# A two-layer graph network: the node table ahead of the keys, its store in two halves, two counts on VectorE, one group of gathers ahead of the key rows

## The chip, the cores and the metric

One core of a Trainium2 chip runs the whole kernel in one launch. The metric is the device time in microseconds; the median of three runs is shown, and beside it one execution that the hardware profiler recorded. TensorE does the matrix products, VectorE and ScalarE the elementwise work, GpSimd (POOL in the profile) issues the gathers, SyncE (SP) most of the plain DMAs.

## The reference

There are 6250 nodes with 64 features and 200,000 edges, sorted by destination. The first layer is a relational convolution with 32 edge types over 4 basis matrices, the second a residual block of two mean-aggregating convolutions:

```
h = max(layernorm(x), 0)
msg[e] = sum_b (h[src[e]] @ weight[b]) * w_comp[etype[e], b] * edge_weight[e]
x = x + relu(segment_sum(msg, dst) + bias)
h = max(layernorm(x), 0)
conv(v, Wl, b, Wr) = (segment_sum(v[src], dst) / max(count, 1)) @ Wl + b + v @ Wr
x = x + conv(relu(conv(h, W1_l, b1, W1_r)), W2_l, b2, W2_r)
```

## The kernel before, in words

The edges are cut into tiles of 128, four tiles to a group, eight groups to a step; 49 steps make 392 groups. The kernel has three stages.

**Preparation** (up to about 93 us). Edges are loaded as 128 rows by 13 blocks by 128. VectorE turns destinations and sources into floats and takes the smallest and largest destination of each tile; TensorE transposes these bounds into `tiles_t`, which SP stores to `tiles_dram` and loads back, spread over all partitions, as `tile_high`. Three strands then run side by side:

- *The node table.* VectorE computes layer norm and ReLU of x (lines 855 to 884; `xc` is the result, `norm_mid` the centred rows, `halves` are columns 0 to 24 and 25 to 48, XH = 25); ScalarE squares the halves (line 657) and takes the root (line 661). ScalarE's queue stores `xc` to `tables[0]` (lines 667 and 669, the second for the last 106 nodes). This is the table that the gathers read.
- *The keys.* For each edge two numbers, by which the second layer's windows are found, are made by two VectorE instructions (lines 868 and 870) and stored by SP to `keys_dram` (line 420, 1.66 MB).
- *The window starts.* For each of the 784 windows (WP = 112 partitions by WC = 7) the kernel counts how many tiles end below the window's first destination: seven counts over `tile_high`, on ScalarE as the sum of signs (line 672), which line 898 turns from a sum of signs into a count. The counts (`tile_cnt_i`) are the indices by which POOL gathers 7 key rows (line 597); VectorE counts in those (line 950), and the window starts go through DRAM to SP's registers.

**The loop** (about 93 to 2040 us). For each group POOL issues four indirect gathers of 128 table rows (`gather_group`, line 582) into one of eight buffers; before a group it waits for the group's indices (`idx`, a ScalarE copy, line 649) and until the buffer's last user is done (`mm_done`). VectorE makes one-hot matrices and weights, TensorE multiplies; beside them the window matrices of the second layer are built, read by ScalarE and stored.

**The dense stage** (about 2040 us to the end) runs the second layer from the stored matrices on TensorE at full clock.

Each engine works in the order in which its program is written, and waits at semaphores; the order is written out by hand. On POOL this order is: wait for the table and `tiles_stored`; `KEYS_AFTER` = 2 groups of gathers; wait for the counts and the stored keys; 7 key rows; the rest of the first 8 groups; then the loop over the other 48 steps. On SP it is: `tiles_dram` store and the load of `tile_high`, the keys store, the tile bounds (`meta_dram`) and their loads, the first edge types, and the tile rows (line 432); then the window starts.

The lines on which the order around the change rests (POOL, then ScalarE):

```
            for u in range(KEYS_AFTER):
                gather_group(0, idx_ready, 0, u)
            pool.wait_ge(tile_cnt_ready, 1)
            pool.wait_ge(keys_stored, 16)
...
            for c in range(WC):
                if c == 3:
                    act.wait_ge(table_rows_ready, 1)
```

Of the kernel before, what the change touches and what calls it, by code (L numbers as in the profile page):

```python
# [6 lines left out]
def gnn_kernel(nc, x, src, dst, etype, weight_e, w_basis, w_comp, bias,  # L7
# [22 lines left out]
    ALU, ACT, AX = mybir.AluOpType, mybir.ActivationFunctionType, mybir.AxisListType.X  # L30

    P = 128
# [16 lines left out]
    TALL = BLK * P  # L49
    NBLK = -(-N // P)  # L50
# [2 lines left out]
    XMAX = -(-N // WIN)  # L53
    XN = N // P
    XREST = N - XN * P
    KEYS_AFTER = 2
    XH = (XN + 2) // 2
    ST = U * TPG
    PAD = 1_000_000
# [6 lines left out]
    WP, WC = 112, NW // 112  # L66
# [14 lines left out]
    tables = [nc.dram_tensor(f"table{k}", (N, D), f32).ap() for k in range(3)]  # L81
# [10 lines left out]
    with ExitStack() as ctx:  # L92
# [3 lines left out]
        def sem(name):  # L96
            return ctx.enter_context(nc.semaphore(name))
# [11 lines left out]
        dst_rows_f, src_rows_f = edge_rows_f[:, 0, :, :], edge_rows_f[:, 1, :, :]  # L109

        arena_cols = sb("arena_cols", [P, a_words], f32)
# [17 lines left out]
        thr = sb("thr", [P, 3, WC], f32)  # L129
        tile_cnt = sb("tile_cnt", [P, WC], f32)  # L130
# [45 lines left out]
        keys_all = arena_coef[:, 0:2 * TALL].rearrange("p (b e k) -> p b e k", e=SUB, k=2)  # L176
# [4 lines left out]
        tile_high = arena_win[:, NW:NW + TALL]  # L181
# [6 lines left out]
        norm_mid = arena_rows[:, 0:NBLK * D].rearrange("p (j d) -> p j d", d=D)  # L188
# [23 lines left out]
        xc = sb("xc", [P, NBLK, D], f32)  # L212
# [60 lines left out]
        keys_ready = sem("keys_ready")  # L273
# [5 lines left out]
        tile_high_back = sem("tile_high_back")  # L279
# [5 lines left out]
        tile_signs = sem("tile_signs")  # L285
# [12 lines left out]
        var_ready = sem("var_ready")  # L298
        std_ready = sem("std_ready")
        table_rows_ready = sem("table_rows_ready")  # L300
        table_stored = sem("table_stored")

        idx_ready = sem("idx_ready")
# [240 lines left out]
        @block.gpsimd  # L544
        def _(pool):
            pool.memset(no_type[:, :], -1).then_inc(pool_consts, 1)
            pool.memset(neg_exact[:, :], -float(EXACT)).then_inc(pool_consts, 1)
            pool.memset(ones[:, :], 1.0).then_inc(pool_consts, 1)
            pool.memset(eps[:, :], EPS).then_inc(pool_consts, 1)
            pool.iota(nodes_i[:, :], [[P, STEPS - 2]], base=P, channel_multiplier=0).then_inc(pool_consts, 1)  # L550
            pool.iota(iota_i[:, :], [[1, WIN]], base=0, channel_multiplier=0).then_inc(pool_consts, 1)
            pool.iota(rel_i[:, :], [[0, 1]], base=0, channel_multiplier=1).then_inc(pool_consts, 1)
            pool.iota(shift_i[:, :], [[-WIN, XMAX]], base=-WIN, channel_multiplier=0).then_inc(pool_consts, 1)
            pool.iota(thr_i[:, :], [[WD, WC]], base=0, channel_multiplier=WD * WC).then_inc(pool_consts, 1)
            pool.iota(wbase_i[:, :], [[WCOL, NW]], base=0, channel_multiplier=0).then_inc(pool_consts, 1)
            pool.iota(iota_l_i[:, :], [[1, P]], base=0, channel_multiplier=0).then_inc(pool_consts, 1)
            pool.iota(iota_w_i[:, :], [[1, NBLK], [NBLK, WD]], base=0, channel_multiplier=0).then_inc(pool_consts, 1)
            pool.memset(ident[:, :], 0.0).then_inc(pool_consts, 1)
            pool.memset(from_parts[:, :], 0.0).then_inc(pool_consts, 1)
            pool.wait_ge(pool_consts, 14)  # L560
            pool.affine_select(out=ident[:, :], in_=ident[:, :], compare_op=ALU.not_equal, fill=1.0, base=0,
                               pattern=[[-1, P]], channel_multiplier=1).then_inc(pool_consts, 1)

            for n, (base, wide) in enumerate(((0, HID + 1), (-(HID + 1), HID), (-(2 * HID + 1), HID))):
                if n:
                    pool.wait_ge(from_parts_step, n)
                ins = pool.affine_select(out=from_parts[:, 0:wide], in_=from_parts[:, 0:wide],
                                         compare_op=ALU.not_equal, fill=1.0, base=base,
                                         pattern=[[-1, wide]], channel_multiplier=1)
                ins.then_inc(from_parts_step if n < 2 else pool_consts, 1)  # L570
            pool.memset(faults[:, :], 0.0).then_inc(pool_consts, 1)
            pool.memset(acc[:, 1, :], 0.0).then_inc(pool_consts, 1)

            pool.wait_ge(table_stored, 32)
            pool.wait_ge(tiles_stored, 32)

            def gather_group(k, ready, it, u):
                pool.wait_ge(ready, it * U + (GROUPS * max(k - 1, 0) + u + 1))
                pool.wait_ge(mm_done, it * U + (GROUPS * k + u + 1))
                pool.sem_inc(gathers_begun, 1)  # L580
                for t in range(TPG):
                    pool.indirect_dma_start(  # L582
                        rows[:, u, t, :], None, tables[k],
                        bass.IndirectOffsetOnAxis(ap=idx[:, u, t:t + 1].bitcast(u32), axis=0),
                    ).then_inc(gathered[u], 16)

            def gathers(k, ready):
                with pool.Fori(0, STEPS) as it:
                    for u in range(U):
                        gather_group(k, ready, it, u)  # L590
# [6 lines that stand above are left out]
                pool.indirect_dma_start(  # L597
                    key_rows[:, c, :], None, keys_dram,
                    bass.IndirectOffsetOnAxis(ap=tile_cnt_i[0:WP, c:c + 1].bitcast(u32), axis=0),
                ).then_inc(key_rows_in, 16)  # L600
            for u in range(KEYS_AFTER, U):
                gather_group(0, idx_ready, 0, u)
            with pool.Fori(1, STEPS) as it:
                for u in range(U):
                    gather_group(0, idx_ready, it, u)
            pool.wait_ge(fault_known, 1)
            fault = pool.value_load(fault_i[0:1, 0:1], min_val=0, max_val=1)
            with pool.If(fault > 0):
                for k in (1, 2):
                    pool.wait_ge(table_stored, 32 * k + 32)  # L610
                    gathers(k, idx_ready_sage)
            pool.nop()

        @block.scalar
        def _(act):
# [45 lines left out]
            act.activation(stat[:, 3, 0:NBLK], stat[:, 2, 0:NBLK], ACT.Sqrt).then_inc(std_ready, 1)  # L661
            act.wait_ge(thr_ready, 1)
            act.wait_ge(tile_high_back, 16)
            for c in range(WC):
                if c == 3:
                    act.wait_ge(table_rows_ready, 1)
                    act.dma_start(tables[0][0:P * XN, :].rearrange("(p j) d -> p j d", p=P),
                                  xc[:, 0:XN, :]).then_inc(table_stored, 16)
                    act.dma_start(tables[0][P * XN:N, :], xc[0:XREST, XN, :]).then_inc(table_stored, 16)
                if c:  # L670
                    act.wait_ge(tile_signs, c)
                act.activation(scratch, tile_high, ACT.Sign, bias=thr[:, 2, c:c + 1], scale=-1.0,
                               accum_out=tile_cnt[:, c:c + 1]).then_inc(tile_signs, 1)
# [119 lines left out]
        def _(dve):  # L793
# [10 lines left out]
            link = chain(dve_step)  # L804
# [55 lines left out]
            for js in halves:  # L860
# [4 lines left out]
            tr = ps[0:BLK, 6, 0:3 * P].rearrange("b (k n) -> b k n", k=3)  # L865
            link(dve.tensor_copy(tiles_t[:, :, :], tr[:, 0:2, :]))
            dve.nop().then_inc(tiles_ready, 1)
            dve.scalar_tensor_tensor(out=keys_all[:, :, :, 0], in0=dst_rows_f, scalar=float(NBLK), in1=blk_of,
                                     op0=ALU.mult, op1=ALU.add)
            link(dve.scalar_tensor_tensor(out=keys_all[:, :, :, 1], in0=blk_of, scalar=-float(P), in1=src_rows_f,  # L870
                                          op0=ALU.mult, op1=ALU.add))
            dve.nop().then_inc(keys_ready, 1)

            for h, js in enumerate(halves):
                dve.wait_ge(squared, h + 1)
# [3 lines left out]
            link(dve.reciprocal(st[:, 1, :], st[:, 3, :]))  # L879
            scale = st[:, 1, :].unsqueeze(2).to_broadcast([P, NBLK, D])  # L880
            dve.wait_ge(mid_ready, 2)
            link(dve.scalar_tensor_tensor(out=xc[:, 0:NBLK, :], in0=norm_mid, scalar=0.0, in1=scale,
                                          op0=ALU.max, op1=ALU.mult))
            dve.nop().then_inc(table_rows_ready, 1)

            by_group = tr.rearrange("b k (g t) -> b k g t", t=TPG)
            dve.tensor_reduce(low_high_t[:, 0, :], by_group[:, 0, :, :], axis=AX, op=ALU.min)
# [6 lines left out]
            link(dve.tensor_copy(meta_t[:, :, :], low_high_t[:, :, :]))  # L894
            dve.nop().then_inc(meta_ready, 1)

            dve.wait_ge(tile_signs, WC)
            link(dve.tensor_scalar(tile_cnt[:, :], tile_cnt[:, :], 0.5, TALL / 2, ALU.mult, ALU.add))
            link(dve.tensor_copy(tile_cnt_i[:, :], tile_cnt[:, :]))
            dve.nop().then_inc(tile_cnt_ready, 1)  # L900

# [59 lines left out]
            link(dve.tensor_scalar(lens, lens, float(P * WVIS), None, ALU.is_gt, ALU.add, accum_out=faults[32:33, 3:4]))  # L961
            link(dve.tensor_scalar(faults[32:33, 4:5], starts[:, NW - 1:NW], float(E - P * WVIS), None, ALU.is_lt))
            dve.wait_ge(keys_stored, 16)
            dve.wait_ge(table_stored, 32)
            dve.wait_ge(parts_ready, 1)
            dve.wait_ge(s_consts, CONST_DMAS)

# [695 lines left out]
```

## Time and profile before

| | |
|---|---|
| Median of three runs | 2331.36 us (2325.47, 2331.36, 2331.76) |
| Profiled execution: its time | 2332.34 us |
| Profiled execution: span from first to last instruction | 2330.4 us |
| Busy: PE, PE weight load, DVE, ACT, POOL | 71%, 47%, 76%, 43%, 65% |
| Mean granted TensorE clock | 0.748 of full |
| POOL's gathers (line 582) | 1568, mean 957 ns, 1500.3 us busy |

Times are microseconds from the span's start. PE is TensorE, DVE VectorE, ACT ScalarE; SPq and ACTq are the DMA issues of SyncE and ScalarE. L582 is line 582 of the kernel. The span is shorter than the execution's own time by what lies around it (1.94 us). In a row of a timeline stand the start, the duration (with xN, of N instructions in a row together), engine, line, operation, output<-input, and in brackets the idle time before it and what ended that.

### The profile page before, as it was taken

The numbers are of one execution on the slowest core, as the hardware profiler recorded it, in microseconds if no ns is written. First come the engines' busy times: TensorE is split into PE (matmuls) and PEld (weight loads), VectorE is DVE, ScalarE is ACT, GpSimd is POOL, SyncE is SP. The second block draws the span as 40 slices with busy tenths as digits, with TensorE's granted clock in tenths as the row PEclk, the third lists the DMA queues.
The fourth block names the chain that finished last, engine by engine and source line by source line (L and its number), as shares of the span: only waits on it lengthen the run. The fifth ranks groups of instructions, "written<-read, shape, count | busy, mean of one in ns | idle before, by whom it ended". The sixth has DMA issues, their size and how long they took to land.

```text
span 2330.4 us, 64619 instructions
## 1 busy us (share of the span) xinstructions
PE 1646.7 (71%) x16490; PEld 1094.2 (47%) x16491; DVE 1781.2 (76%) x7264; ACT 994.8 (43%) x3223; POOL 1517.4 (65%) x1599
## 2 busy tenths in 40 slices
PE   1367676767676767767676777676666777679999
PEld 1244454444444444445444444454444445456665
DVE  7689898988888888888888879888887988833200
ACT  4245454544454545444454545444444544411000
POOL 3777777777777777777777777777777777700000
PEclk7577777776676777676776767767776766769999
DMA  5323323232322323232322323232322322368284
GB/s 175 86 61 69 66 63 69 60 70 60 69 61 60 69 60 62 60 69 61 69 60 61 69 53 69 61 69 60 69 61 60 69 60 62 59 164 301 83 296 160
DMA packets 301702, 196.20 MB, mean 84 GB/s; under 512 B 183007, under 2 KB 247943, under 8 KB 301163
## 3 DMA queue, kind: packets, MB, share of 16 engines
q1 hardware_dynamic: 242679, 136.61, 20.5%
q0 software_dynamic: 50512, 52.28, 13.0%
q10 hardware_dynamic: 8244, 5.00, 0.7%
q14 instruction: 252, 2.06, 0.3%
q8 instruction: 15, 0.25, 0.0%
HBM read 145.31 MB, written 49.20 MB: 83 GB/s over the span
## 4 chain that ended last, share of the span: by engine, by line
POOL 39%; PE 23%; issue 19%; DVE 10%; DMA 5%; DVEq 2%; ACT 1%; POOLq 1%; SPq 0%; ACTq 0%
POOL rows L582 39%; PE ps L1497 9%; PE ps L1369 5%; DMA rows<-table,idx 4%; DVE arena_win L1091 3%; PE ps L1386 3%; DVE arena_win L1079 3%; PE ps L1419 3%; PE ps L1507 1%; ACT arena_win L733 1%; PE ps L1530 1%; DVE wts L989 1%; PE ps L1510 0%; POOLq L580 0%; DVEq L1114 0%
## 5 line engine op out<-in xcount | busy, mean ns | idle before, releaser
L582 POOL DMA_INDIRECT rows<-table,idx x1568 | 1500.3, 957 | 514.8 <-issue 457.2
L1369 PE MATMUL ps<-arena_win 128*128 128x392 bf16 x2352 | 699.6, 420 | 309.4 <-DVE arena_win L1091 264.0
L1079 DVE TENSOR_SCALAR arena_win<-ps,keys 128x128 bf16<-128x128 f32 x2352 | 797.6, 339 | 59.0 <-PE ps L1369 54.2
L730 ACT ACTIVATE edge_rows_f<-ps 128x392 fp8e4<-128x392 f32 x784 | 389.1, 496 | 1021.2 <-PE ps L1369 1016.8
L1091 DVE TENSOR_SCALAR arena_win<-iota_q,key_rel 128x392 bf16<-128x392 f16 x2352 | 774.0, 329 | 0.0
L733 ACT ACTIVATE arena_win<-ps,neg_exact 128x392 bf16<-128x392 f32 x784 | 457.0, 583 | 0.0
L1386 PE MATMUL ps<-wts,rows 128*64 128x48 f32 x6272 | 339.6, 265 | 147.8 <-DMA rows<-table,idx 133.0
L1386 PEld LDWEIGHTS ps<-wts,rows 128*64 128x64 f32 x6272 | 288.2, 176 | 329.5 <-issue 300.1
L1369 PEld LDWEIGHTS ps<-arena_win 128*128 128x128 bf16 x2352 | 198.5, 112 | 509.3 <-issue 237.8
L1419 PEld LDWEIGHTS ps<-edge_rows_f,arena_rows 128*97 128x97 bf16 x4802 | 329.4, 157 | 28.9 <-issue 12.3
L1419 PE MATMUL ps<-edge_rows_f,arena_rows 128*97 128x64 fp8e4 x4802 | 324.7, 233 | 0.0
L989 DVE TENSOR_TENSOR wts<-hot,ps 128x384 f32<-128x384 f32 x392 | 211.9, 541 | 0.0
L1359 PE MATMUL ps<-comp_parts,types_hot 128*128 128x16 bf16 x1200 | 40.2, 175 | 186.2 <-DVE types_hot L971 186.2
L971 DVE TENSOR_SCALAR types_hot<-types,rel_of_p 128x1024 bf16<-128x1024 int32 x50 | 41.1, 821 | 162.9 <-issue 159.1
L733 ACT ACTIVATION_READ_ACCUMULATOR arena_win<-ps,neg_exact x784 | 159.7, 204 | 0.0
L1359 PEld LDWEIGHTS ps<-comp_parts,types_hot 128*128 128x128 bf16 x1200 | 35.8, 104 | 219.7 <-issue 219.7
L1296 DVE TENSOR_TENSOR node_rows_a<-ps,recip_cnt 128x256 f32 (+1 forms) x13 | 5.3, 410 | 123.3 <-PE ps L1507 123.3
L1131 DVE TENSOR_TENSOR hot<-ps,arena_cols 128x96 f32<-128x96 f32 x392 | 96.7, 247 | 0.1
L750 ACT ACTIVATE acc<-ps 97x512 f32<-97x512 f32 (+1 forms) x26 | 14.9, 573 | 161.8 <-PE ps L1497 161.8
L649 ACT ACTIVATE idx<-arena_cols 128x4 int32 (+1 forms) x400 | 81.1, 204 | 0.0
L1109 DVE TENSOR_TENSOR acc<-acc,ps 128x48 f32 x393 | 75.3, 192 | 3.3 <-PE ps L1386 3.3
L1004 DVE TENSOR_TENSOR key_rel<-keys,arena_win 128x6 f32<-128x6 f32 x392 | 60.6, 155 | 8.5 <-DMA keys<-keys_dram 5.0
(178 smaller groups left out, 1059.7 us busy)
## 6 DMA issues: line engine op xcount, KB each, us to landing
a_dram<-edge_rows_f SPq DMA_DIRECT2D x101, 392.0 KB
types<-types_dram SPq DMA_DIRECT2D x204, 128.0 KB
rows<-table,idx POOLq DMA_INDIRECT x1568
keys<-keys_dram SPq DMA_DIRECT2D x784, 3.0 KB
arena_cols<-a_dram SPq DMA_DIRECT2D x4, 3136.0 KB, 10.4
acc<-a_dram SPq DMA_DIRECT2D x4, 3136.0 KB, 10.8
arena_coef<-a_dram SPq DMA_DIRECT2D x4, 3136.0 KB, 10.7
early_dram<-edge_rows_f SPq DMA_DIRECT2D x101, 28.0 KB
```

Source lines behind the costliest of these rows:

```text
L582: pool.indirect_dma_start(rows[:, u, t, :], None, tables[k], bass.IndirectOffsetOnAxis(ap=idx[:, u, t:t + 1].bitcast(u32), axis=0),).then_ ...
L649: act.activation(idx[:, u, :], src_cols[:, bass.ds(tile0, TPG)], ACT.Copy).then_inc(ready, 1)
L730: act.activation(a_half[:, s // HW, :, (s % HW) * WD:(s % HW + 1) * WD], win.rearrange("p (b d) -> p b d", d=WD), ACT.Copy, saturate=True)
L733: act.activation(above[:, :], win, ACT.Relu, bias=neg_exact[:, 0:1], accum_out=above_sum[:, bass.ds(it * WPS + s, 1)]).then_inc(win_read, 1)
L989: return dve.tensor_tensor(into, hots.unsqueeze(2).to_broadcast([P, TPG, NB, WIN]), cf.unsqueeze(3).to_broadcast([P, TPG, NB, WIN]), ALU.mult)
L1079: dve.tensor_scalar(row_hot[:, j, v, :], iota_l, keys[:, 2 * u + j, v, 1:2], None, ALU.is_equal)
L1091: ins = dve.tensor_scalar(col_hot[:, j, v, :], iota_q[:, :], key_rel[:, u % 2, j, v:v + 1], None, ALU.is_equal)
L1131: dve.tensor_tensor(hot[:, u % 2, :, :], near, rel.unsqueeze(2).to_broadcast([P, TPG, WIN]), ALU.is_equal).then_inc(onehot_ready if k == 0 ...
L1369: ins = pe.matmul(ps[:, 3 + j, 0:WCOL], row_hot[:, j, v, :], col_hot[:, j, v, :], start=v == 0, stop=v == WVIS - 1)
L1386: ins = pe.matmul(ps[half * D:(half + 1) * D, slot, 0:2 * WIN], rows[:, u, t, :], weights[:, t, 2 * half:2 * half + 2, :].rearrange("p b w ...
L1419: ins = pe.matmul(early_ps, parts1[:, b, :], a_half[:, h, b, :], start=b == 0, stop=b == NBLK - 1)
L1497: ins = pe.matmul(ps[0:H3W, bank, 0:halves * HDST], parts[:, b, :], a_buf[buf][:, 0:halves, b * HDST:(b + 1) * HDST], start=q == 0, stop=q ...
```

## The change

Four edits.

1. VectorE's two key instructions go from ahead of the sums of squares to behind the table's product. The product is split into the two column halves, each announced by a new semaphore, `table_half_ready`.
2. ScalarE stores half 1 before its first count, half 2 and the short rest before its second count (before: the whole table before the fourth count). Three DMAs now count up `table_stored`, so its waits go from 32 to 48 (in the branch for later tables, which these inputs don't take, likewise).
3. ScalarE makes five of the seven counts; VectorE makes the last two as compare-and-add over `tile_high`, after the tile bounds and before the scaling. The scaling covers the five.
4. `KEYS_AFTER` goes from 2 to 1: POOL issues one group of gathers, not two, ahead of the key rows.

```diff
-    KEYS_AFTER = 2
+    KEYS_AFTER = 1
+    COUNTS_DVE = 2
...
-            pool.wait_ge(table_stored, 32)
+            pool.wait_ge(table_stored, 48)
...
-            for c in range(WC):
-                if c == 3:
-                    act.wait_ge(table_rows_ready, 1)
-                    act.dma_start(tables[0][0:P * XN, :].rearrange("(p j) d -> p j d", p=P),
-                                  xc[:, 0:XN, :]).then_inc(table_stored, 16)
+            by_partition = tables[0][0:P * XN, :].rearrange("(p j) d -> p j d", p=P)
+            for c in range(WC - COUNTS_DVE):
+                if c == 0:
+                    act.wait_ge(table_half_ready, 1)
+                    act.dma_start(by_partition[:, 0:XH, :], xc[:, 0:XH, :]).then_inc(table_stored, 16)
+                if c == 1:
+                    act.wait_ge(table_half_ready, 2)
+                    act.dma_start(by_partition[:, XH:XN, :], xc[:, XH:XN, :]).then_inc(table_stored, 16)
                     act.dma_start(tables[0][P * XN:N, :], xc[0:XREST, XN, :]).then_inc(table_stored, 16)
...
-            dve.scalar_tensor_tensor(out=keys_all[:, :, :, 0], in0=dst_rows_f, scalar=float(NBLK), in1=blk_of,
-                                     op0=ALU.mult, op1=ALU.add)
-            link(dve.scalar_tensor_tensor(out=keys_all[:, :, :, 1], in0=blk_of, scalar=-float(P), in1=src_rows_f,
-                                          op0=ALU.mult, op1=ALU.add))
-            dve.nop().then_inc(keys_ready, 1)
...
-            link(dve.scalar_tensor_tensor(out=xc[:, 0:NBLK, :], in0=norm_mid, scalar=0.0, in1=scale,
-                                          op0=ALU.max, op1=ALU.mult))
+            for js in halves:
+                link(dve.scalar_tensor_tensor(out=xc[:, js, :], in0=norm_mid[:, js, :], scalar=0.0,
+                                              in1=scale[:, js, :], op0=ALU.max, op1=ALU.mult))
+                dve.nop().then_inc(table_half_ready, 1)
             dve.nop().then_inc(table_rows_ready, 1)
+            dve.scalar_tensor_tensor(out=keys_all[:, :, :, 0], in0=dst_rows_f, scalar=float(NBLK), in1=blk_of,
+                                     op0=ALU.mult, op1=ALU.add)
+            link(dve.scalar_tensor_tensor(out=keys_all[:, :, :, 1], in0=blk_of, scalar=-float(P), in1=src_rows_f,
+                                          op0=ALU.mult, op1=ALU.add))
+            dve.nop().then_inc(keys_ready, 1)
...
-            dve.wait_ge(tile_signs, WC)
-            link(dve.tensor_scalar(tile_cnt[:, :], tile_cnt[:, :], 0.5, TALL / 2, ALU.mult, ALU.add))
+            dve.wait_ge(tile_high_back, 16)
+            for c in range(WC - COUNTS_DVE, WC):
+                link(dve.tensor_scalar(arena_cols[:, 0:TALL], tile_high, thr[:, 2, c:c + 1], None, ALU.is_lt, ALU.add,
+                                       accum_out=tile_cnt[:, c:c + 1]))
+            dve.wait_ge(tile_signs, WC - COUNTS_DVE)
+            link(dve.tensor_scalar(tile_cnt[:, 0:WC - COUNTS_DVE], tile_cnt[:, 0:WC - COUNTS_DVE], 0.5, TALL / 2,
+                                   ALU.mult, ALU.add))
```

## Rows read from the trace of the kernel before

**Rows 1.** The page: the chain that ended last, share of the span by engine.

```profile
POOL 39%; PE 23%; issue 19%; DVE 10%; DMA 5%; DVEq 2%; ACT 1%; POOLq 1%; SPq 0%; ACTq 0%
```

**Rows 2.** POOL's waits: line, what it waited for, us in total, times, longest.

```profile
POOL rows L582 <- issue: 457.2, 1500, 0.3
POOL rows L582 <- DMA table<-xc: 37.2, 1, 37.2
POOL rows L582 <- ACT idx L649: 18.6, 61, 0.3
```

**Rows 3.** Timeline of POOL, 47 to 102 us.

```profile
47.55 1.12 POOL L582 DMA_INDIRECT rows<-table,idx  x1 [37.20 <-DMA table<-xc]
...
52.84 2.45 POOL L582 DMA_INDIRECT rows<-table,idx  x1 [0.30 <-issue]
55.60 0.94 POOL L582 DMA_INDIRECT rows<-table,idx  x1 [0.30 <-issue]
...
60.58 2.17 POOL L597 DMA_INDIRECT arena_rows<-keys_dram,tile_cnt_i  x1 [0.30 <-issue]
...
101.47 0.95 POOL L582 DMA_INDIRECT rows<-table,idx  x1 [0.31 <-issue]
```

**Rows 4.** The chain that ended last, in order: start, us, what.

```profile
39.95 6.67 DMA table<-xc
...
2034.38 5.26 DMA rows<-table,idx
```

**Rows 5.** Timeline of ScalarE, 25 to 100 us.

```profile
25.47 3.15 ACT L657 ACTIVATE xc<-arena_rows 128x1600 f32<-128x1600 f32 x2 [1.64 <-DVE arena_rows L862]
...
99.76 0.20 ACT L649 ACTIVATE idx<-arena_cols 128x4 int32 x1
```

**Rows 6.** Timeline of VectorE, 27 to 72 us.

```profile
27.58 1.89 DVE L868 SCALAR_TENSOR_TENSOR arena_coef<-edge_rows_f,arena_cols 128x1664 f32<-128x1664 f32 x1 [0.15 <-DVE rows L866]
...
31.42 3.61 DVE L876 TENSOR_REDUCE stat<-xc 128x25 f32<-128x1600 f32 x2
...
36.06 3.43 DVE L882 SCALAR_TENSOR_TENSOR xc<-arena_rows,stat 128x3136 f32<-128x3136 f32 x1
...
40.97 0.18 DVE L894 CAST meta_t<-low_high_t 13x64 int32<-13x64 f32 x1
48.06 0.17 DVE L898 TENSOR_SCALAR tile_cnt<-tile_cnt 128x7 f32<-128x7 f32 x1 [6.91 <-ACT arena_coef L672]
48.27 0.38 DVE L899 CAST tile_cnt_i<-tile_cnt 128x7 int32<-128x7 f32 x1
...
52.61 1.87 DVE L918 TENSOR_TENSOR arena_coef<-edge_rows_f 128x1651 f32<-128x1651 f32 x1
54.52 1.87 DVE L919 TENSOR_SCALAR_CACHE_REDUCE arena_coef<-arena_coef 128x1651 f32<-128x1651 f32 x1
...
64.64 0.17 DVE L945 CAST comp_parts<-comp_r 128x16 bf16<-128x16 f32 x1
71.90 0.35 DVE L950 TENSOR_SCALAR_CACHE_REDUCE arena_coef<-arena_rows,thr 112x128 f32<-112x128 f32 x1 [7.09 <-DMA arena_rows<-keys_dram,tile_cnt_i]
```

**Rows 7.** Four stretches: length, engines' busy, granted clock, DMA share, GB/s.

```profile
38.00:39.00 1.00, 0.00 (x0) 0.00 (x0) 1.00 (x1) 0.99 (x2) 0.00 (x0) 0.50 0.00 0
40.00:41.00 1.00, 0.00 (x0) 0.00 (x0) 0.83 (x6) 0.97 (x3) 0.00 (x0) 0.50 0.88 369
43.00:44.00 1.00, 0.00 (x0) 0.00 (x0) 0.00 (x0) 1.00 (x1) 0.00 (x0) 0.50 1.02 393
45.00:46.00 1.00, 0.00 (x0) 0.00 (x0) 0.00 (x0) 1.00 (x1) 0.00 (x0) 0.50 0.11 27
```

**Rows 8.** DMA issues: queue, count, KB each, median us from issue to landing.

```profile
keys_dram<-arena_coef SPq DMA_DIRECT2D x1, 1664.0 KB, 6.6
arena_win<-tiles_dram SPq DMA_DIRECT2D x1, 832.0 KB, 4.4
```

**Rows 9.** ScalarE's counts: shortest/median/longest ns, first and last start.

```profile
L672 ACT ACTIVATE arena_coef<-arena_win,thr x7: 1665/1681/1682, 35.4 to 46.3; 128x1664 f32<-128x1664 f32 x7
```

More of the change, by code:

```diff
@@ L300, in gnn_kernel @@
         table_rows_ready = sem("table_rows_ready")
+        table_half_ready = sem("table_half_ready")
         table_stored = sem("table_stored")
@@ L609, in _ @@
                 for k in (1, 2):
-                    pool.wait_ge(table_stored, 32 * k + 32)
+                    pool.wait_ge(table_stored, 32 * k + 48)
                     gathers(k, idx_ready_sage)
@@ L963, in _ @@
             dve.wait_ge(keys_stored, 16)
-            dve.wait_ge(table_stored, 32)
+            dve.wait_ge(table_stored, 48)
             dve.wait_ge(parts_ready, 1)
```

## The prediction

> **What bounds the kernel now.** I read the page's chain first: POOL's gather line carries the largest share, and most of its "issue" is the gap behind each gather [rows 1]. That alone doesn't say that POOL never waits, so the second view is POOL's waits. One wait is long, 37.2 us for the table; every other one is 0.3 us at the longest, the same as the gap in which nothing is waited for [rows 2]. From its first gather at 47.55 us POOL runs through all 1568 gathers without a break, one slot being 0.94 + 0.30 = 1.25 us [rows 3]. The last gather starts at 2034.38, lands 5.26 us later, and 290.8 us of other work follow (2330.4 - 2039.6) [rows 4]. So the end moves with POOL's stream and with nothing else, as long as POOL doesn't come to wait for the compute loop. The third view says how far that is: group 8 may be gathered when ScalarE's index copy at 99.76 is done (99.96); POOL took it at 101.47, a margin of 1.51 us [rows 3, 5].
>
> Two things hold the stream's start: the table store lands at 46.62 (39.95 + 6.67), and POOL's first gather comes 0.93 us after that [rows 3, 4]. Before the stream is regular the seven key-row gathers stand in it, which need the tile counts and the stored keys.
>
> **The change part by part.**
>
> *The keys behind the table on VectorE.* The two key instructions fill 27.58 to 31.42, 3.84 us [rows 6]. Without them the first sum of squares may start at 27.58; ScalarE's squares, two of 1.6 us from 25.47, are ready in time for both halves [rows 5]. From the sums to the table product takes 36.06 - 31.42 = 4.64 us [rows 6], so the product starts at 32.2. Its 3.43 us fall into 25/49 and 24/49, 1.75 and 1.68; with some 0.1 us for the added instruction and its empty increments, the halves are ready at 34.1 and 35.8. The keys follow to 39.7, and the tile bounds then end where they ended before, at 41.2 [rows 6], because VectorE's work up to there is only reordered.
>
> *The table in halves.* The whole store moved its 1.57 MB from 40 to 44, four slices of which the first went at 369 and the last at 393 GB/s; the slice of 45 to 46 moves 27 KB, about the size of the short second store, and the semaphore comes 2.6 us after the bulk [rows 4, 7]. Half 1 (800 KB, 2.05 us at that rate) is issued at 34.1 and moved by 36.6; half 2 (736 KB) is issued at 35.8 and the short rest by 36.5, both before half 1 is through; the bulk ends at 38.5, and with the same 2.6 us the table has landed at 41.1. Bounds: from below the 832 KB load's 4.4 us from issue [rows 8], 35.8 + 4.4 = 40.2; from above the last store's 6.67 us over again [rows 4], 36.2 + 6.7 = 42.9. I take 41.1, since it is built of the store's own rate and tail. POOL's first gather is then at 42.0, 5.5 us earlier.
>
> The Trainium skill, page "SBUF — State Buffer", section "Summary: rules for kernel authors", advises one DMA and not several where a transfer is bound by DMA. By it half 1 buys nothing, the upper bound holds, and the sum below comes to about 2328.1. The trace shows a store whose bulk is bound by its rate, but the first half's bytes are gone before the second half's would start, so I keep the earlier landing.
>
> *One group ahead of the key rows.* Four gathers bring POOL to 42.0 + 4 x 1.25 = 47.0. There it waits for two things.
> Tile counts: VectorE's two take about 1.93 us each (the fault count of 1651 elements takes 1.87 [rows 6], 1664 and the accumulator's read a little more), 41.2 to 45.1. ScalarE's five, at a pitch of (46.3 - 35.4) / 6 = 1.81 [rows 9], start at 34.5, pause for the second issue until 36.5, and end at 43.7. VectorE is last; the scaling and cast (48.06 to 48.65, 0.6 us) give 45.7. That is before 47.0. The counts do not hold up POOL's first gathers either: a gather under the same form of count took 0.94 [rows 3, 6].
> Keys: the store is issued at 39.7 instead of 31.4 and took 6.6 us [rows 8]: 46.3, and 0.93 for POOL to resume, 47.2. From below nothing is gained, since POOL is busy to 47.0. From above, if it had to share with a whole table store (4 us of movement), 50.3 and 51.2. In the trace of before the two stores don't meet: nothing moves in the slice between them [rows 7]. In the new order the bulk is through at 38.5, so only tails meet; I take 46.5, and the key rows start at 47.4.
> Before, four gathers after 47.55 would have ended at 52.55 without stalls; so POOL is 5.1 us ahead there. The order of gathers and key rows in itself costs POOL nothing: 39 slots stand before group 8 either way.
>
> *Stalls inside the stream.* A gather that meets a VectorE instruction with two inputs in SBUF is held to its end: 2.45 for 0.94 under the 1.87 us subtraction of 52.61, and 2.17 in the first key row; one between them is like the latter [rows 3, 6]. Three such instructions (the two adjacent differences and the base subtraction) cost 1.5 + 1.2 + 1.2 = 3.9 us before. They move 3 us earlier with the counts and still fall in the stream, so they cost the same within 1.5 us to either side (each between nothing and 1.8). The moved key instructions, of the same kind, end at 39.7, before the first gather.
>
> *What is late next.* Key rows landed at 71.90, 11.3 us after their first gather, with one stall inside; from 47.4 and with three inside, 61.2. VectorE's own work ended at 64.81 and waited 7.09 us [rows 6]; moved 3 us it ends at 61.8 and becomes the last. SP's loads queued behind the keys store (group bases, first types, tile rows) may hold VectorE by another microsecond. So the loop starts some 9 to 10 us earlier, and POOL's margin at group 8 rises to about 6. Of this gain nothing reaches the end but cover: POOL waits if the loop moves by less than 5 - 1.5 = 3.5 us.
>
> **The sum.** 5.1 us, rounded to 5.0 for small waits: the last gather at 2029.4, span 2325.4. The profiled execution took 2332.34 and would take 2327.3; the median of the runs, 2331.36, lies 1.0 below it: **2326.4**. That is 0.2%, under the 0.3% (7 us) which a measurement of this kernel can tell from none; the runs shown spread over 6.3 us.
>
> **The rivals.**
> - *The stores eat it.* The table lands at 42.9 as one store would, or the keys and the table's tail meet and the key rows start at 49 to 51. For it: the 2.6 us tail is unexplained. Against: nothing large moves beside the table. Gain 1 to 3.7: 2328 to 2330.
> - *More than counted.* The tail shrinks with a smaller bulk before it, the table lands at 40.2 and the keys at 45; the key rows then start when POOL or the counts allow, 46.0, a gain of 6.5, and stalls that fall out well add up to 1.5: 2323.4 to 2325.
> - *The loop takes over.* VectorE is held by the tile rows or group bases behind the 1.66 MB keys store on SP's queue, the loop moves by under 3.5 us, and POOL waits at group 8: gain 1.5 plus that shift, 2326 to 2330. For it: the tile bounds and their loads are issued behind 1.66 MB that have just begun to move. Against: VectorE has 7 us of slack to eat first.
> - *Slower: the keys become the gate.* Place: POOL's wait before the key rows, with all 1564 further gathers queued behind it. Each microsecond past 46.1 costs one; at a landing of 51.2 nothing is left of the gain, and from 58.2 on it is slower by 0.3%. At 60, 2340. For it: the store is issued 8.3 us later than it was and now stands on the path. Against: it would need nearly 19 us where 6.6 were taken. The Trainium skill, page "DMA: Bandwidth & Descriptors", section "Issuing engines are not separate DMA queues", says that transfers of different engines interleave on the same 16; by that alone an overlap costs the smaller of the two remainders, which is the first rival's price and not this one's.
>
> **How the numbers follow.** Forecast (gain 4 to 6.5) 0.60, stores 0.14, more 0.13, loop 0.08, slower 0.05. Faster by over 0.3%: the larger part of "more" and the forecast's lucky runs, 0.18; slower 0.05; within, 0.77. The forecast's own range is 2324 to 2329; the stores' rival carries it to 2331, "more" and the runs' spread to 2321.5.
>
> **What would show it.** Right: first gather near 42.0, the first key row fifth in POOL's stream near 47.4, two more counts on VectorE between 41 and 45, no POOL wait over 0.3 us after that, last gather near 2029.4. The stores' rival shows as a first gather past 43 or a POOL gap before the key rows; the loop's as a gap at group 8 or later. I am wrong if the last gather moves by another amount than the key rows do, or if the time after it isn't 291 us.

## The result, and the profile after

The changed kernel takes 2321.47 us (median of 16 executions, 2315.97 to 2327.02), the kernel before 2330.81 in the same comparison (16 executions, 2324.15 to 2336.26). The ratio is 0.9962, with a 95% interval of 0.9951 to 0.9974: 0.38% faster, 6 to 11 us, where 5.0 us and "within 0.3%" had been forecast. The profiled execution has a span of 2317.9 us, against 2330.4 before, so the two profiles differ by 12.5 us, more than the medians do.

The timeline of POOL in the changed kernel, from 30 to 97 us, answers [rows 3]:

```profile
41.43 1.12 POOL L584 DMA_INDIRECT rows<-table,idx  x1 [31.08 <-DMA table<-xc]
42.85 0.95 POOL L584 DMA_INDIRECT rows<-table,idx  x1 [0.31 <-issue]
44.11 0.94 POOL L584 DMA_INDIRECT rows<-table,idx  x1 [0.30 <-issue]
45.36 0.94 POOL L584 DMA_INDIRECT rows<-table,idx  x1 [0.30 <-issue]
47.63 1.13 POOL L599 DMA_INDIRECT arena_rows<-keys_dram,tile_cnt_i  x1 [1.33 <-DMA keys_dram<-arena_coef]
...
51.53 2.05 POOL L599 DMA_INDIRECT arena_rows<-keys_dram,tile_cnt_i  x1 [0.30 <-issue]
...
55.11 2.47 POOL L599 DMA_INDIRECT arena_rows<-keys_dram,tile_cnt_i  x1 [0.30 <-issue]
...
59.12 2.24 POOL L584 DMA_INDIRECT rows<-table,idx  x1 [0.30 <-issue]
...
95.85 0.94 POOL L584 DMA_INDIRECT rows<-table,idx  x1 [0.30 <-issue]
```

The first gather comes at 41.43 instead of 47.55, the key rows are fifth in the stream and wait 1.33 us for the stored keys, three gathers are held by VectorE, and group 8 is taken at 95.85 instead of 101.47. POOL's waits, the columns as in [rows 2], show one new entry and no other wait above the usual gap:

```profile
POOL rows L584 <- issue: 454.1, 1490, 0.3
POOL rows L584 <- DMA table<-xc: 31.1, 1, 31.1
POOL rows L584 <- ACT idx L651: 20.1, 66, 0.3
...
POOL arena_rows L599 <- DMA keys_dram<-arena_coef: 1.3, 1, 1.3
```

VectorE's timeline shows the new order, which answers [rows 6]: the product in two pieces, the keys behind it, the two counts, and then the fault checks.

```profile
32.44 1.83 DVE L883 SCALAR_TENSOR_TENSOR xc<-arena_rows,stat 128x1600 f32<-128x1600 f32 x1
34.42 1.76 DVE L883 SCALAR_TENSOR_TENSOR xc<-arena_rows,stat 128x1536 f32<-128x1536 f32 x1 [0.15 <-DVE xc L883]
36.43 1.89 DVE L887 SCALAR_TENSOR_TENSOR arena_coef<-edge_rows_f,arena_cols 128x1664 f32<-128x1664 f32 x1 [0.25 <-DVE xc L883]
...
42.05 1.95 DVE L906 TENSOR_SCALAR_CACHE_REDUCE arena_cols<-arena_win,thr 128x1664 f32<-128x1664 f32 x1 [0.20 <-DVE meta_t L901]
...
46.33 0.17 DVE L911 CAST tile_cnt_i<-tile_cnt 128x7 int32<-128x7 f32 x1
...
50.91 1.87 DVE L930 TENSOR_TENSOR arena_coef<-edge_rows_f 128x1651 f32<-128x1651 f32 x1
...
63.61 0.35 DVE L962 TENSOR_SCALAR_CACHE_REDUCE arena_coef<-arena_rows,thr 112x128 f32<-112x128 f32 x1 [0.17 <-DVE comp_parts L957]
```

The last row is the count in the key rows: it starts 8.3 us earlier than in [rows 6] and no longer waits for the gathers (0.17 us idle, not 7.09). The chain of waits has the last gather at 2029.08, which answers [rows 4]:

```profile
2029.08 5.32 DMA rows<-table,idx
```

That is 5.3 us earlier, 2034.38 - 2029.08. The other 7.2 us of the two spans' difference lie behind it: 296.0 us from the last gather to the end before, 288.8 after, with the same work in both. There TensorE's granted clock differs. Stretches of the kernel before (length, busy us of PE, PE weight load, DVE, ACT and POOL, granted clock, DMA share, GB/s):

```profile
2036.00:2056.00 20.00, 6.83 (x38) 4.45 (x36) 7.33 (x39) 4.71 (x19) 0.00 (x0) 0.50 0.43 96
2060.00:2062.00 2.00, 0.27 (x5) 0.27 (x5) 0.00 (x0) 0.00 (x0) 0.00 (x0) 1.00 0.36 50
2064.00:2086.00 22.00, 20.67 (x78) 14.69 (x77) 7.05 (x31) 2.05 (x4) 0.00 (x0) 0.50 0.70 201
2087.00:2149.00 62.00, 61.60 (x384) 43.60 (x381) 20.65 (x75) 8.13 (x14) 0.00 (x0) 1.00 0.89 291
```

And of the changed kernel:

```profile
2034.00:2051.00 17.00, 5.93 (x35) 4.29 (x35) 5.49 (x30) 3.65 (x16) 0.00 (x0) 0.50 0.40 113
2055.00:2060.00 5.00, 3.64 (x29) 3.27 (x28) 0.00 (x0) 0.28 (x1) 0.00 (x0) 0.50 0.10 19
2061.00:2136.00 75.00, 72.57 (x455) 51.65 (x455) 27.72 (x105) 10.34 (x18) 0.00 (x0) 1.00 0.91 295
```

Before, the clock rises to full at 2059.5 while TensorE is idle, falls back to half (1.2 of 2.4 GHz) at 2063.0 and stays there through 22 us of nearly unbroken matrix products; after, it rises once within this stage and stays. So the dense stage doesn't run at full clock from its start, as the description of the kernel had it. The questions for the experiments are: how much of the gain is POOL's, which edit gives it, and does the dense stage's part belong to the change or to the single execution?

### The profile page after: what moved, and what is told of

The parts are those of the page before. It is cut to its first block, busy times and chain, and to the rows that moved or that the text cites. A ratio compares the mean times of both kernels' runs of the same rounds, so it can differ in the third digit from the quotient of the medians.

```text
span 2317.9 us, 64624 instructions
## 1 busy us (share of the span) xinstructions
PE 1646.4 (71%) x16490; PEld 1095.2 (47%) x16491; DVE 1776.8 (77%) x7269; ACT 990.1 (43%) x3219; POOL 1517.3 (65%) x1599
## 4 chain that ended last, share of the span: by engine, by line
POOL 31%; PE 26%; issue 18%; DVE 16%; DMA 5%; DVEq 3%; ACT 1%; SPq 1%; POOLq 1%; ACTq 0%
POOL rows L584 31%; PE ps L1509 9%; PE ps L1381 6%; DVE arena_win L1103 5%; DVE arena_win L1091 4%; PE ps L1431 4%; DMA rows<-table,idx 4%; PE ps L1398 3%; DVE wts L1001 1%; PE ps L1519 1%; ACT arena_win L738 1%; DVEq L1126 1%; PE ps L1542 1%; PE ps L1407 1%; DVEq L1125 1%
## 5 line engine op out<-in xcount | busy, mean ns | idle before, releaser
L1371 PE MATMUL ps<-comp_parts,types_hot 128*128 128x16 bf16 x1200 | 40.2, 175 | 169.0 <-DVE types_hot L983 169.0
L1371 PEld LDWEIGHTS ps<-comp_parts,types_hot 128*128 128x128 bf16 x1200 | 35.8, 104 | 202.2 <-issue 202.2
```

## Experiments

Positions on POOL are given from the start of VectorE's first cast (the destinations' landing), since that start differs by up to half a microsecond between executions. By it the first gather stands at 36.2 in the profile of before and at 29.8 after, group 8 at 90.1 and 84.3, the last gather at 2023.0 and 2017.5. Means carry their standard error.

### One group ahead of the key rows, alone

```diff
-    KEYS_AFTER = 2
+    KEYS_AFTER = 1
```

> The kernel before with one edit, one group of gathers ahead of the key rows instead of two. Theory A (only POOL's stream counts; the dense stage's length differs from one execution to the next by itself): 39 slots stand before group 8 either way and the table lands at 46.6 as before, so the last gather stays at 2034 and the time at 2330 to 2331, although the loop starts some 5 us earlier. Theory B (the earlier start of the compute loop shortens what follows the last gather): the last gather stays and the time falls by about 3.5 us, to 2327. Theory C (the dense stage's clock is tied to when the last gather lands): as A.

Measured: 2330.68 us, ratio 1.0003 [0.9992, 1.0013]. The key rows come 7.5 us earlier and the loop's first window instruction on VectorE starts at 87.17 instead of 93.08, but the first gather stands at 36.2, group 8 at 89.6 and the last gather at 2024.2. The rows are the loop's first window instruction before, then the same and the last gather in this kernel:

```profile
93.08 0.17 DVE L1004 TENSOR_TENSOR key_rel<-keys,arena_win 128x6 f32<-128x6 f32 x1 [5.01 <-DMA keys<-keys_dram]
...
87.17 0.17 DVE L1004 TENSOR_TENSOR key_rel<-keys,arena_win 128x6 f32<-128x6 f32 x1 [4.43 <-DMA keys<-keys_dram]
2035.75 0.94 POOL L582 DMA_INDIRECT rows<-table,idx  x1 [0.30 <-issue]
```

A loop that starts six microseconds earlier is worth nothing by itself: theory B is out.

### The change with two groups ahead again

```diff
-    KEYS_AFTER = 1
+    KEYS_AFTER = 2
```

> The changed kernel with two groups of gathers ahead of the key rows again. POOL then still has gathers to issue when the keys land, so its 1.33 us wait there goes and 0.3 us remain: first gather at 41.4, last gather at 2028.1, 1.0 us earlier than in the changed kernel; the loop starts about 3 us later, which costs nothing while POOL has its margin at group 8 (4.55 us in the changed kernel). Theory A: 2320.5. Theory B: 2321.5 to 2323, since the loop starts later. Theory C: 2320 to 2321.

Measured: 2320.54 us, ratio 0.9961 [0.9946, 0.9976] (7 executions). POOL's wait for the keys is gone and group 8 stands at 83.0, 1.2 us earlier than in the changed kernel, as expected. The last gather isn't earlier: 2017.9. Between group 8 and the last gather the stream took 1934.9 us instead of 1933.2 and lost it again (see the last section). From the changed kernel it can't be told apart.

### Only the table ahead of the keys and the halves

```diff
-    KEYS_AFTER = 1
-    COUNTS_DVE = 2
+    KEYS_AFTER = 2
+    COUNTS_DVE = 0
```

> The changed kernel with all seven counts on ScalarE and two groups ahead of the key rows: of the change only the table ahead of the keys and its store in halves are left. The counts end near 48.3, POOL is busy with its two groups to 51.5, so nothing waits: first gather at 41.4, last gather at 2028 to 2029. Theory A: 2320.5 to 2321.5, as much as the whole change gives. Theory B: about 2323, since the loop starts 7 us earlier than before and not 9. If the counts on VectorE matter: 2323 or more and a POOL gap ahead of the key rows.

Measured: 2323.50 us, ratio 0.9972 [0.9963, 0.9980]. No POOL gap ahead of the key rows; group 8 at 82.9, last gather at 2018.4. Two of the four edits give 6.2 of the gain (mean 2323.6 +- 0.7 against 2329.8), and the place of group 8 is as early as with all four. So the two counts on VectorE and the one group ahead show no gain of their own on POOL. The time is 2 us above what theory A named, and the mean 1.8 +- 1.0 above the changed kernel's, hardly more than chance. POOL's stream doesn't show where that would come from. In this profile 295.0 us follow the last gather, but it was taken of the second slowest of the twelve executions (2326.81).

### The change with POOL held back

```diff
             pool.wait_ge(table_stored, 48)
             pool.wait_ge(tiles_stored, 32)
+            for n in range(10):
+                pool.memset(pad[:, :], 0.0).then_inc(pad_done, 1)
+                pool.wait_ge(pad_done, n + 1)
```

(the tile `pad` and the semaphore `pad_done` are declared further up)

> The changed kernel with about 5.4 us of idle fills on POOL (ten fills of a tile that nothing reads) between the table's landing and the first gather, so that POOL's stream stands where it stood before the change. Theory A: the time rises by what the last gather moves, to 2326.5 to 2327.5, and stays 3 to 4 below before only if that part was more than chance. Theory B: 2327 to 2329 (the loop starts some 3 us later than in the changed kernel). Theory C: back to 2330, the full time of before, and the time after the last gather is near 296 again.

Measured: 2328.34 us, ratio 0.9991 [0.9980, 1.0002]. POOL's timeline in this kernel shows the fills and the first gather behind them:

```profile
40.26 5.76 POOL L581 MEMSET pad<- 128x512 f32 x10 [29.91 <-DMA table<-xc]
46.97 1.12 POOL L589 DMA_INDIRECT rows<-table,idx  x1 [0.94 <-POOL pad L581]
```

The last gather moves to 2022.6, 5.1 us later than after the change, and the mean of all executions rises by 6.1 +- 1.2 (2327.9 against 2321.8 of the 28 executions of the changed kernel, counted with those below). Everything else of the change is still in it. So most of the gain is where POOL's stream begins. The 1.9 +- 1.0 that stays below before is too little to tell A from C; some 0.4 of it may be the stream, which the fills held back not quite as far (last gather at 2022.6, before at 2023.0).

### Both kernels without the dense stage

The dense stage is left out on every engine, and the node rows are stored as they stand, so that the span ends some 28 us behind the start of the last gather. The cut in the TensorE program, as an example:

```diff
             with pe.Else():
-                sage_dense()
+                pe.nop()
```

> The kernel before without its dense stage (that part of the computation is left out; the node rows are stored as they are): its time ends some 33 us after the last gather, at 2065 to 2070. To be read with the same cut of the changed kernel. Theory A: the two differ by 5.0 to 6.0 us, what the last gather moves, and each kernel's executions lie within 2 to 3 us instead of 11 to 12, so the spread and the rest of the measured 9 us come from the dense stage. Theory D (the rest of the gain arises before the dense stage, in executions that were not profiled): they differ by 8 to 9.

> The changed kernel without its dense stage (left out in the same way). Theory A: 5.0 to 6.0 us below the same cut of the kernel before. Theory D: 8 to 9 below.

Measured: 2063.89 us (2063.14 to 2065.26) and 2056.46 us (2055.78 to 2057.54), five executions each. The spread falls from 12 us to 2, as theory A had it: most of the spread is made in the dense stage. The difference is 7.4, between the two theories, so the pair was run again.

> The kernel before without its dense stage again (that part is left out), for more executions: five gave 2064.1. What is to be told apart by the pair: the gain ahead of the dense stage is the 5.0 that was forecast, or about 7.4 as the first five of each showed. Expected 2063.5 to 2064.5 by the second, 2062 by the first.

> The changed kernel without its dense stage again: five executions gave 2056.7. If the gain ahead of the dense stage is 7.4: 2056 to 2057.5. If it is 5.0 and the first five fell low: 2058 to 2059.

Measured: 2062.60 and 2058.25, a difference of 4.7 in the means, so this pair speaks for the 5.0 that was forecast. Over ten executions each the means are 2063.46 +- 0.37 and 2057.41 +- 0.36, and the gain ahead of the dense stage is **6.05 us, from 7.4 +- 0.5 in the first pair and 4.7 +- 0.7 in the second**. The pairs were run in two rounds on two chips, and differ by 2.8 +- 0.8, more than the scatter within them explains; so the mean is known to one or two microseconds only. The ten executions of each kernel lie within 3.4 and 3.8 us.

The whole kernels differ by 8.0 +- 0.8 (means over 86 and 28 executions). What is left for the dense stage is 2.0 us, with an uncertainty of some 1.6 if half the pairs' difference is taken for that of their mean: it can't be told from nothing. The cut kernels also differ from the whole ones in one place ahead of the dense stage. The first gather of the kernel before stands at 35.3 and 35.2 in the two profiles of its cut, but at 36.2 in both whole profiles with this preparation (before, and one group ahead alone); the changed kernel's stands at 29.9 in both profiles of its cut and at 29.8 to 29.9 in the whole. So the cut pair holds 5.4 us of earlier start and the whole pair 6.4, and up to 1 us of what is left may lie there and not in the dense stage. This row is of the first cut, whose first cast starts at 11.49:

```profile
46.77 1.12 POOL L559 DMA_INDIRECT rows<-table,idx  x1 [36.42 <-DMA table<-xc]
```

### TensorE kept busy ahead of the dense stage

```diff
+            def warm(n):
+                for _ in range(n):
+                    pe.matmul(ps[:, 3, 0:512], types_hot[:, 0:128], types_hot[:, 0:512], start=True, stop=True)
...
+                warm(5)
```

(the call stands behind each of the three last small stages)

> The changed kernel with 15 extra products of 512 columns into a bank that nothing reads, five after each of TensorE's last three small stages ahead of the dense stage (0.2 to 0.45 us each, in gaps of 2 to 3 us). In the profiles so far the granted clock is at half for 8 to 50 us around the start of the dense stage, and what follows the last gather is 287 us where it rises early and 296 where it falls back or rises late. If TensorE's work just ahead of the dense stage decides: the clock is up earlier in every execution, the time after the last gather is 284 to 288, the median 2316 to 2318 and the spread half of 11 us. If it doesn't reach over the 5 us in which TensorE waits for the branch: 2321 as the changed kernel, or 1 to 2 more where the extra products delay the chain.

Measured: 2322.75 us (2320.52 to 2329.09), ratio 0.9974 [0.9963, 0.9985]. The dense stage begins 24.1 us after the last gather instead of 21.4 to 22.1, the clock is full 33 us after it, and the mean is 2.0 +- 1.1 above the changed kernel's. The clock doesn't rise earlier for the extra products, the last of which ends 4.6 us before the dense stage's first product: the second expectation. That TensorE's wait for the branch is the reason was not shown.

### The table in one store

```diff
-                if c == 0:
-                    act.wait_ge(table_half_ready, 1)
-                    act.dma_start(by_partition[:, 0:XH, :], xc[:, 0:XH, :]).then_inc(table_stored, 16)
                 if c == 1:
                     act.wait_ge(table_half_ready, 2)
-                    act.dma_start(by_partition[:, XH:XN, :], xc[:, XH:XN, :]).then_inc(table_stored, 16)
+                    act.dma_start(by_partition[:, 0:XN, :], xc[:, 0:XN, :]).then_inc(table_stored, 16)
```

(the waits for `table_stored` count two DMAs again)

> The changed kernel with the table stored by one DMA (and the short one) when both halves are ready, all else as changed. If the halves are worth what the sum said: the table lands 1.8 us later than in the changed kernel, first gather at 43.3, and since POOL then meets the stored keys without a wait (four gathers to 48.3, keys at 46.7), the key rows start at 48.3 instead of 47.6 and the time rises by 0.7, to 2322. By the rule that a split buys nothing: first gather at 41.4 to 42 and no change, 2321. If the keys store then meets the table's bulk: key rows at 49 or later, 2323 or more.

Measured: 2323.19 us (6 executions), ratio 0.9963 [0.9949, 0.9978]. The first gather comes 2.1 us later than in the changed kernel (31.9 against 29.8), and the key rows no longer wait; this is POOL's timeline:

```profile
43.25 1.12 POOL L584 DMA_INDIRECT rows<-table,idx  x1 [32.90 <-DMA table<-xc]
...
48.69 0.94 POOL L599 DMA_INDIRECT arena_rows<-keys_dram,tile_cnt_i  x1 [0.30 <-issue]
```

By the key rows, 1.3 us of the halves' 2.1 are left (37.4 against 36.0, from the first cast). The keys store, issued at 39.95 while the whole table still moved, took 7.8 us to land and not 6.6, so the keys were stored just before POOL came to them. In the time nothing can be told: the mean is 2321.9 +- 1.3, the changed kernel's 2321.8 +- 0.7. The rule of the Trainium skill on which the prediction's other sum rested (page "SBUF — State Buffer", section "Summary: rules for kernel authors": one DMA and not several) doesn't decide the landing here: two stores let the first gather start 2.1 us sooner, since the first goes while the second half is still computed.

### The short store with the first half

```diff
-            for js in halves:
+            for js in reversed(halves):
```

(on VectorE; besides, two groups ahead of the key rows, and ScalarE stores columns 25 to 47 and the last 106 nodes first, then columns 0 to 24)

> The changed kernel with two groups ahead of the key rows and the table's column halves in the other order, so that the short store of the last 106 nodes goes with the first half and one large store of 800 KB is the last. In the profiles the table has landed 3.9 to 4.4 us after the short store's issue, about 2 us after the bulk was through. If that tail belongs to the short store behind a bulk: first gather 1 to 1.9 us earlier (28.0 to 28.9 us after the first cast, where 29.9 stands), last gather as much earlier, time 2318 to 2319.5. If any store carries such a tail: the last one is 64 KB larger, first gather 0.2 us later to 0.3 earlier, time as with two groups, 2320.

Measured: 2321.04 us, ratio 0.9962 [0.9948, 0.9976]. First gather at 29.8, as with the other order. Chain of waits:

```profile
35.86 4.15 DMA table<-xc
40.08 0.86 issue
40.95 1.12 POOL rows L584
```

The last store is now one of 800 KB and lands 4.15 us after its issue; with two groups ahead and the short store last it was 3.89 after that one's issue. The tail doesn't go with the short store: the second expectation.

### The changed kernel again

> The changed kernel once more, on the same chip as the run before it, for more executions and another profile of what follows the last gather. Its 16 executions gave a mean of 2321.1. Theory A': last gather 2017 +- 1.5 us after the first cast (11.3), then 287 to 296 us by chance; mean 2321 +- 1.

Measured: 2323.53 us (2315.96 to 2327.30), ratio 0.9976 [0.9964, 0.9989]. Mean 2322.75 +- 1.1, a little above the expected window; last gather at 2015.6, and 286.9 us from there to the end. Against the kernel before of the same round the gain is 6.5 +- 1.3 us, where the first comparison had 8.8 +- 1.3 by the means. This second median is 0.24% faster.

What follows the start of the last gather, in us, in all profiles that have the dense stage (the clock read in half-microsecond stretches):

| Kernel | Last gather to end | Clock full for good, after the last gather |
|---|---|---|
| before | 296.0 | 52 |
| POOL held back | 296.5 | 53 |
| table alone | 295.0 | 52 |
| one store | 292.6 | 43 |
| TensorE kept busy | 291.9 | 33 (dense stage 2 us late) |
| order alone | 291.7 | 42 |
| short store first | 291.6 | 42 |
| changed | 288.8 | 31 |
| two groups | 287.0 | 25 |
| changed, again | 286.9 | 25 |

The time goes with the moment at which the clock rises for good. Two profiles of one kernel differ by 6 us in that moment, and kernels that differ only in their preparation by 28.

## Why the prediction was right, and where it was wrong

**What bounds the kernel.** Right: POOL's stream never waits behind its start, and holding that start back takes most of the gain away, while an earlier loop alone gives none.

**The keys behind the table.** First and second half were ready at 34.3 and 36.2 instead of 34.1 and 35.8; this execution began 0.24 us later than the one before, and the second piece's link cost 0.15 more than I had.

**The halves.** The first gather was forecast at 42.0 and came at 41.43 with that offset. Two misses partly cancel: the bulk was through at 39.0 and not 38.5, and the table landed some 1.5 us behind it (0.93 ahead of the gather, 40.5) and not 2.6. Against [rows 3] the start moved by 6.1 us where 5.5 were forecast.

**One group ahead.** Key rows forecast at 47.4, measured 47.63, held by the keys and not by the counts, as the sum had it. The counts ended 0.8 later than forecast (46.5), behind this cover. POOL's gathers under them took 0.94 to 0.95. The Trainium skill, page "SBUF — State Buffer", section "Who interferes with whom", says that the form of `tensor_scalar` which also writes out its accumulator can't enter the two-port modes, and that outside these an instruction with at most one input in SBUF doesn't contend with GpSimd; these rows agree.

**The stalls.** Three, of 1.1, 1.5 and 1.3 us (2.05, 2.47 and 2.24 for 0.94): 3.9, as before.

**What is late next.** VectorE, as forecast, at 63.6 and not 61.8: its work moved by 1.4 us and not 3. The counts ended 0.8 later than forecast, 0.59 us of idle time instead of 0.15 follow them, and it waited 0.32 us for the tile rows. The loop started 8.9 us earlier, and group 8's margin is 4.55 us by ScalarE's index copy, which ends at 91.30:

```profile
91.10 0.20 ACT L651 ACTIVATE idx<-arena_cols 128x4 int32 x1
```

**The sum.** For the last gather 2029.4 was forecast and 2029.08 measured. That they meet to 0.3 us is partly luck: the second profile of the changed kernel has 2027.16. Over executions the part ahead of the dense stage is 6.05 us, 7.4 and 4.7 in the two pairs, where the sum said 5.0.

**The step that failed** is the one that I didn't work out: "290.8 us of other work follow", taken from one execution and set as fixed. Counted in the same way, from the last gather's landing, 283.5 us follow in the changed kernel's profile (2317.9 - 2034.4). From the last gather's start it is 287 to 296 us over ten profiles, and the 296.0 that I took lies at the upper end. By the last sign that the prediction gave for being wrong, it was wrong here. I had named the spread of 6.3 us in three runs and given it no cause, although it lies where one stage starts at half clock. So the forecast's 5.0 us met 9.3 in the first comparison's medians, 6.5 in the second round's means and 8.0 in the mean of all executions; some 6 of the 8.0 lie ahead of the dense stage. The outcome is the one to which I had given 0.18, faster by over 0.3%, and 2321.47 lies 0.03 us beyond the end of the range (2321.5). The second round's 0.24% would have fallen within.

The rival that came out nearest, "more than counted", had the right size, but only its first step came in part: the table landed at 40.5, near its 40.2, on a tail of 1.5 us instead of 2.6. That the smaller bulk was the reason isn't shown: behind a whole store the tail is 1.7 to 2.7 us in five profiles, behind two stores 1.2 to 2.0 in six. Its other steps didn't come: the keys landed at 46.7 and not 45, the key rows started at 47.6 and not 46.0, and the stalls didn't fall out.

**What stays open.** Whether the 2.0 us that are left belong to the dense stage at all, and to the change. For it: of the seven profiles whose stream begins early, four have the clock back for good within 33 us of the last gather, and none of the three whose stream begins late; if the four fell on the ten at random, that would happen once in six. Against: the table alone begins early and has 295.0. More executions would have to settle it; that the clock is tied to the point at which the stage starts was neither shown nor excluded.

## What to carry to other kernels

Where one engine's stream has no gap from its first instruction to its last, price a change by when that stream starts and by the waits inside it, and price an earlier start of anything else at nothing. A single profile gives the stream to within a microsecond or two; what lies behind it may carry the whole spread of the executions, so take the profile of a second execution before that part is set as fixed. If the forecast is near the limit of the measurement, cut the noisy stage off in both kernels: the spread fell from some 12 us to 2 among five executions and under 4 among ten. Then repeat the pair in another round, and look whether the cut kernels still start as the whole ones do: here the two pairs gave 7.4 and 4.7.

## What the runs showed of the hardware

- TensorE's clock at the start of the dense stage. It is at half from 5.7 us after the last gather at the latest, stays there while TensorE is busy about a third of the time (6.83 of 20 us before), and comes back for good 25 to 53 us after the last gather. In six of ten profiles it rises 24 to 26 us after the last gather; in two of these it stays (two groups; changed, again), in four it falls again after 3 to 7 us, although the products run nearly without a break afterwards (20.67 of 22 us at half clock before). The profiles don't show what decides whether it stays. In the kernel with POOL held back there is no first rise, and the clock stays at half for all of this:

```profile
2055.00:2086.00 31.00, 27.23 (x129) 20.74 (x130) 7.20 (x31) 2.33 (x5) 0.00 (x0) 0.50 0.66 179
2087.00:2149.00 62.00, 61.60 (x384) 43.60 (x383) 20.45 (x75) 7.93 (x14) 0.00 (x0) 1.00 0.87 292
```

- POOL's loop isn't as even as its waits suggest. The 1536 gathers from group 8 on are busy for 1464.4 to 1468.6 us in total (14 profiles; one takes 0.944 us in the median, and 23 to 37 of them over 1.05), so the last gather differs by up to 3 us between executions whose group 8 stands at the same place (2014.9 and 2018.1 in the two cuts of the changed kernel, with group 8 at 83.5 and 83.6). This is what hid the microsecond that two groups ahead of the key rows had won.
- A store's landing. Where the table goes in two stores, its last one landed 3.9 to 4.4 us after its issue, whether it was 26.5 KB behind a larger one or 800 KB. That is 1.2 to 2.0 us after the bulk was through, and for most of this time a trickle still moved. In the changed kernel the bulk is through at 39.0, 28 GB/s follow to 40.2, and the table has landed at about 40.5 (the columns as in [rows 7]):

```profile
38.00:39.00 1.00, 0.00 (x0) 0.00 (x0) 1.00 (x2) 0.97 (x3) 0.00 (x0) 0.50 1.18 436
39.00:40.20 1.20, 0.00 (x0) 0.00 (x0) 1.12 (x1) 1.20 (x1) 0.00 (x0) 0.50 0.13 28
40.20:41.00 0.80, 0.00 (x0) 0.00 (x0) 0.67 (x4) 0.77 (x3) 0.00 (x0) 0.50 0.00 0
```
